# Pair weights stored from 128 rows instead of 125, and the key one-hots weighed on GpSimd instead of VectorE, in a four-layer graph network on one core

**Profile.** How to read it: one execution, slowest core, us unless ns; L and a number is a source line. 1 busy time by engine, 2 the same in 40 slices (tenths; PEclk the granted TensorE clock), 3 DMA queues, 4 the chain that set the end, 5 groups by cost and what they waited for, 6 DMA issues and landing times. The chain is left out here.

```text
span 7889.8 us, 111595 instructions
## 1 busy us (share of the span) xinstructions
PE 6118.2 (78%) x32572; PEld 4498.1 (57%) x32573; DVE 4354.1 (55%) x7888; ACT 2977.0 (38%) x7414; POOL 2115.4 (27%) x2115
## 2 busy tenths in 40 slices
PE   6566666648998877888887595888887599587998
PEld 5265666644555444655554483666665588366666
DVE  7544444420001455888886525999997411786333
ACT  0043443423444234555553231555444332233333
POOL 0000000000000033777773151777774122000000
PEclk9877776769998888999998697999998799788999
DMA  1144444433332057777774243777775332321000
GB/s 38 34 148 149 149 146 149 150 116 103 104 96 62 3 182 279 229 228 229 231 228 104 71 141 118 237 238 234 234 237 142 116 108 97 128 93 39 8 12 20
DMA packets 544416, 1071.07 MB, mean 136 GB/s; under 512 B 71164, under 2 KB 361872, under 8 KB 530487
## 3 DMA queue, kind: packets, MB, share of 16 engines
q0 software_dynamic: 156320, 549.61, 22.9%
q1 hardware_dynamic: 381076, 509.18, 20.2%
q10 hardware_dynamic: 6560, 6.55, 0.3%
HBM read 764.83 MB, written 300.26 MB: 135 GB/s over the span
## 5 line engine op out<-in xcount | busy, mean ns | idle before, releaser
L2185 POOL DMA_INDIRECT rows<-l_kv,index_staged x1708 | 1729.9, 1013 | 707.5 <-issue 493.6
L2298 PE MATMUL sum<-messages,hot 128*128 128x260 f32 (+1 forms) x3416 | 955.4, 409 | 52.8 <-issue 24.2
L2274 PE MATMUL q<-queries,spread 128*128 x5136 | 716.0, 286 | 132.3 <-DVE rows L2435 85.9
L2244 ACT ACTIVATE messages<-rows,messages 128x64 f32<-128x64 f32 (+1 forms) x3392 | 774.3, 323 | 0.0
L2298 PEld LDWEIGHTS sum<-messages,hot 128*128 128x128 f32 x3416 | 607.0, 195 | 156.1 <-issue 73.3
L2274 PEld LDWEIGHTS q<-queries,spread 128*128 128x128 bf16 x5136 | 488.4, 101 | 324.4 <-issue 218.8
L2435 DVE TENSOR_TENSOR rows<-q,rows 128x512 f32<-128x512 f32 x854 | 573.0, 683 | 148.9 <-DMA rows<-l_kv,index_staged 147.3
L588 DVE TENSOR_TENSOR hot_lane<-lanes_b,unit_lane 128x1920 bf16<-128x1920 bf16 x97 | 209.4, 2158 | 660.9 <-PE weight_window L608 660.8
L2441 DVE TENSOR_REDUCE sc<-rows 128x32 f32<-128x2048 f32 (+1 forms) x214 | 487.4, 2279 | 1.8
L639 PEld LDWEIGHTS weight_window<-lane_f,key_w 128*125 128x125 f32 x2910 | 480.9, 260 | 0.1
L639 PE MATMUL weight_window<-lane_f,key_w 128*125 128x128 f32 x2910 | 480.9, 342 | 0.0
(11 more groups left out here) (532 smaller groups left out, 11404.4 us busy)
## 6 DMA issues: line engine op xcount, KB each, us to landing
edge_counts<-count_stage SPq DMA_DIRECT2D x32, 2875.0 KB
pair_weights<-weight_stage SPq DMA_DIRECT2D x32, 2875.0 KB
rel<-slot_rel SPq DMA_DIRECT2D x218, 256.0 KB
counts<-edge_counts SPq DMA_DIRECT2D x8, 4800.0 KB
first_part<-in_L_ffn_first SPq DMA_DIRECT2D x32, 1030.0 KB
pairs<-pair_weights SPq DMA_DIRECT2D x250, 125.0 KB
rows<-l_kv,index_staged POOLq DMA_INDIRECT x1708
edge_attr<-in_attr SPq DMA_DIRECT2D x124, 208.0 KB
```

The source lines that it names most:

```text
L2185: pool.indirect_dma_start(out=rows[:, u * 2 + n, j, :], out_offset=None, in_=table, in_offset=bass.IndirectOffsetOnAxis(ap=staged[:, u, n ...
L2244: act.activation(messages[:, 1, j, h, 0:HD], rows[:, u * 2 + 1, j, D + h * HD:D + (h + 1) * HD], ACT.Copy, scale=messages[:, 1, j, h, HD:H ...
L2274: ins = pe.matmul(q_ps[g % QUERY_BANKS][:, r, :], spread[:, t[1] * 2 + n, g * RUN % U + r, :], qs[:, bass.ds(tile, 1), m, :], start=m == 0 ...
L2298: ins = pe.matmul(sum_ps[g % 2][:, 0:W], hot[:, n, j, :], messages[:, n, j, :, :].rearrange("p h d -> p (h d)"), start=r == 0, stop=r == R ...
```

**Old kernel.**

| | us |
|---|---|
| median of three runs | 7893.16 (7884.82 to 7912.25) |
| the profiled execution | 7891.96 |
| its span, first to last instruction | 7889.8 |
| first compare of the stage, first issue of the phase behind it | 370.91, 1694.39 |
| busy in the span: TensorE, its weight loads | 6118.2, 4498.1 |
| VectorE, ScalarE, GpSimd | 4354.1, 2977.0, 2115.4 |
| in the stage: 2910 weight matmuls (line 639) | 480.9 |
| in the stage: 97 `hot_lane`, 97 `hot_key`, 97 `key_w` | 209.4, 204.3, 204.9 |

**Task.**

```python
def _L0_gnn_ref(x, edge_row, edge_col, edge_vals, w, b):
    deg = jax.ops.segment_sum(edge_vals, edge_row, num_segments=n)
    dinv = jnp.where(deg > 0, deg ** (-0.5), 0.0)
    norm_vals = edge_vals * dinv[edge_row] * dinv[edge_col]
    h = x @ w
    msg = norm_vals[:, None] * h[edge_col]
    agg = jax.ops.segment_sum(msg, edge_row, num_segments=n)
    return jax.nn.relu(agg + b)
...
    x = x + _L0_gnn_ref(_layernorm(x, axis=-1), src, dst, edge_weight, L0_gnn_w, L0_gnn_b)
```

**Modification.**

`pair_weights` gets 128 rows in place of 125 and SP stores all 128 partitions of `weight_stage`; rows 125 to 127 hold the zeros that the stage was set to at the start. The reader takes rows 0 to 124. The multiplication of `hot_key` with `unit_weight` is the same instruction on the same tiles, issued by GpSimd behind its two fills, ahead of which it waits for the window's `hot_key`; VectorE no longer has it, nor the wait ahead of it.

```diff
-    k.pair_weights = nc.dram_tensor("pair_weights", [C, GROUP_SLOTS, P], F32, kind="Internal").ap()
+    k.pair_weights = nc.dram_tensor("pair_weights", [P, GROUP_SLOTS, P], F32, kind="Internal").ap()
...
             @block.gpsimd
...
                 pool.memset(count_stage[:, :, :, :], 0.0).then_inc(made, 1)
+                for w in range(WINDOWS):
+                    shape = [P, U, C]
+                    pool.wait_ge(keys_hot, w + 1)
+                    pool.tensor_tensor(key_w[:, w % 2, :, :], hot_key[:, w % 2, :, :],
+                                       unit_w[:, w * U:(w + 1) * U].unsqueeze(2).to_broadcast(shape), ALU.mult
+                                       ).then_inc(keys_weighed, 1)
...
             @block.vector
...
-                    dve.wait_ge(keys_hot, w + 1)
-                    shape = [P, U, C]
-                    dve.tensor_tensor(key_w[:, w % 2, :, :], hot_key[:, w % 2, :, :],
-                                      unit_w[:, w * U:(w + 1) * U].unsqueeze(2).to_broadcast(shape), ALU.mult
-                                      ).then_inc(keys_weighed, 1)
...
                     sp.dma_start(k.pair_weights[:, bass.ds(at, slots), :],
-                                 weight_stage[0:C, b % 2, 0:slots * P].rearrange("p (g c) -> p g c", c=P)
+                                 weight_stage[:, b % 2, 0:slots * P].rearrange("p (g c) -> p g c", c=P)
                                  ).then_inc(weights_stored, 16)
...
-        weights = k.pair_weights.rearrange("(n t) g c -> n t g c", n=E)
+        weights = k.pair_weights[0:PAIR_ROWS, :, :].rearrange("(n t) g c -> n t g c", n=E)
```

**Effect.** The edit saved 0.74% of the run time.

| | before | after | ratio, 95% |
|---|---|---|---|
| median of six runs, us | 7894.06 (7884.82 to 7912.25) | 7835.45 (7827.08 to 7851.74) | 0.9926 (0.9911 to 0.9942) |
| profiled execution, its span | 7891.96, 7889.8 | 7827.08, 7825.5 | |
| first matmul of the first window to that of the last | 372.54 to 1652.15: 1279.6 | 372.77 to 1615.51: 1242.7 | |
| from there to the next phase's first DMA | to 1694.39: 42.2 | to 1641.05: 25.5 | |
| from there to the end of the span | 6195.4 | 6184.5 | |

The changed kernel is 58.6 us faster; 43 were forecast. In the profiled pair 64.3 us of span went: 36.9 in the windows, 16.7 at the end of the stage, and 10.9 in the phases behind it, where the change alters nothing but the array that the first layer reads.

The account below looks back on a forecast made before the run. TensorE was taken as the bound, held back by register reads ("issue") that running stores slow. Terms -20 - 26.7 + 3.5 = -43 us on 7892.0 gave 7849, as a median 7850 us, range 7818 to 7888.

Parts of the forecast that it names:

- step (1): End of the stage: the last weights stores finish sooner, so the next phase starts earlier; 20 us gained, 15 with slow packets.
- (2) second reads, windows 7 and 10 of every twelve: Register reads of a block's second window come after the shorter store and fall to storeless length; gain 26.7 us.
- (3) first reads inside the new store: Last part of 24 slow first reads of a block now meets 16 engines; taken as nothing, -22 to +33 us.
- (3) second read in every fourth block: Seven reads starting 2 us into the new store take 6.9 to 8.1 us; taken as nothing, -8 to +1.
- GpSimd at the start: First weight matmul waits for the moved multiply: +3.5 us under the port lock, +1.3 if both engines run side by side.
- The spread: Weights store from 128 partitions runs on 16 engines instead of five, taking 7.2 us in place of 22.6.
- rival (b): Second reads of a block are not slow because of the store, so their gain is lost: 7877 us; chance 0.14.
- rival (a): Register reads stand still while the 16-engine store runs, 137 us over 24 first reads: 7987 us; chance 0.08.
- Rival (d): GpSimd's multiply is slower than its one traced row and becomes the bound; at 10 us some 7950; chance 0.05.

Follow-up runs that it names:

- experiment 3: The unchanged kernels before and after, run again beside each other on another chip: after 7800.16 against before 7815.44 us, 0.9978.
- Experiment 2: The changed kernel with the store, array and reader of before, so only the multiply on GpSimd is new: 7817.94 us, 1.0000 against before.
- experiment 5: The kernel before with each weights store cut into two DMAs of 112 and 13 partitions: 7884.86 against 7820.65 us, 1.0078.

**Why the prediction was right, and where its steps were off.**

The forecast was 7850 us (7818 to 7888); 7835.45 came. The mechanism is the one foretold: a store spread over 16 engines, an earlier end of the stage and shorter reads behind the store. That the time came within 15 us of it is in part luck: two terms taken as nothing nearly cancelled, 10.9 us came from the phases behind the stage, and the prediction's trace and the result come from a chip on which the reads suffer. On the other kind of chip only step (1) is left of the gain. Step by step, on the chip of the result:

| step | forecast, us | measured, us |
|---|---|---|
| (1) end of the stage | -20 (-15 at worst) | -16.7; on other chips -15.5 to -16.5 |
| (2) second reads, windows 7 and 10 of every twelve | -26.7 | -28.8 (27.2 to 15.9 and 31.3 to 13.8) |
| (3) first reads inside the new store | 0 (-22 to +33) | +7.8 |
| (3) second read in every fourth block | 0 (-8 to +1) | -9.6 (32.1 to 22.5) |
| first and third window of every fourth block | no term | -7.0 (33.7 to 26.7) |
| GpSimd at the start | +3.5 | +2.4 |

- **The spread** came as reckoned from the earlier trace rows: the share was 1.01 and the store took 8 us.
- **Step (1)** held within its two ends. The small packets of the last counts store were the doubt, and the next phase began 16.7 us sooner, nearer to the slow end.
- **Step (2)** held on that chip: where the store is over when the read begins, a read takes 4.03 us and TensorE waits about 2 us. But on another chip the read beside the old store took 4.15 us, and rival (b) holds there: the change is worth 15 to 22 us, the end of the stage alone, 0.2 to 0.25%. The prediction took the sign from one trace and gave rival (b) 0.14; the mechanism is right and its size depends on the chip.
- **Step (3)**, taken as nothing, was two terms that nearly cancel. TensorE's waits for the first reads grew by 7.8 / 24 = 0.3 us each, towards rival (a) but a quarter of the +33. Those for the second reads of every fourth block shrank by 9.6 / 7 = 1.4 us each, beyond the bound of -8 in all. The prediction reckoned with 6.9 to 8.1 us for such a read, by factors of 2.2 and 4.7 beside the store; the seven took 4.9 to 6.2. Window 13's, 6.23 us with the DMA engines busy for 0.84 of it, is 1.5 times a read without a store (4.03), so beside this store a read loses less than beside the counts store (3.2 times). The bounds "-8 to +1" also do not follow from the 7.04 us shown, from which 6.9 to 8.1 is -1 to +8; they follow from 8.0 us, the median of the seven reads before.
- **The rest of the windows**, windows 0 and 2 of every twelve, had no term, and 7.0 us came off there. On the other kind of chip they did not fall (29.0 and 33.7 us in the two traces of experiment 3), so no run shows the change as their cause. With these the windows gained 36.9 us where 26.7 - 3.5 = 23.2 were forecast, and 10.9 us more are outside the stage.
- **GpSimd**: the multiply was sized at 4.2 us from the one row at hand, and took 3.3 us. The conclusion did not hang on it: 3.3 or 4.2 fit into the 8.1 us of the earlier trace rows. Experiment 2 gives 1.0000, and the start cost 2.4 us, between the 1.3 of free running and the 3.5 of the lock, since the multiply was shorter. Rival (d) was far off.
- **Rival (a)** did not come about with 128 rows, yet experiment 5 shows its direction to be real: first reads of up to 17.2 us, and a kernel 64 us slower. The reads are slowed there and do not stand still: window 3's ended at 419.5 us, before the 421.6 that a standstill would have made it. "16 engines" alone did not decide it, and the prediction, which spoke of engines and bytes only, could not have told the two apart.
- **What bounds the kernel** was read rightly, the register reads behind "issue", and the prediction noted that every fourth read costs a third. It did not ask why. That question was worth some 420 us on top of the change (7800.16 to 7377.37 on one chip, with VectorE multiplying), and the change by itself 15 to 59.

**What to carry to other kernels.**

When a wait is put down to "issue", look at the sequencer's register reads, and sort them by the address at which each begins: here rows padded to a multiple of 16 bytes took 117 us off a kernel of 7815 by themselves, and 438 together with the wide store. A store in the background is worth what the work beside it loses to it, which can be 15 us or 321 according to what bounds the stage; so remove the bound first. And a term that rests on how much traffic slows something should be read on more than one chip before its size is trusted.

**What the runs showed of the hardware.**

- Reading 17 registers takes 1.36 us from a row that begins at a multiple of 16 bytes from the tile's start, and 4.04 us from others; beside the stores of a block 4.3 to 4.4 and 11.3 to 13.7 us (windows 12 and 3 of the traces of before and after). Only this tile was tried.
- TensorE stands about 2 us for a read of 4.04 us and not at all for one of 1.36 without a store, and the stage gets a lower clock when it stands often: the same 2910 matmuls cost 486.4 us at a mean grant of 0.71 and 400.8 at 0.89.
- Two stores of nearly the same bytes on 16 engines differ in what they do to a read: the longest first read is 14.3 and 12.4 us beside 128 partitions (the two traces of after), and 17.2 beside 112 + 13.
- Chips are of two kinds: before takes 7894 us in the result and 7880 on one of the four later chips, and 7815 to 7821 on the other three. Where it was traced, most of the difference lies in the wait for reads (435.3 and 362.2 us in all; the read of window 7 beside the store takes 5.99 or 4.15 us). Why, stays open.
